# Routed attention: chosen token rows gathered and added back by indirect DMA, from lists that max_index writes, in place of one-hot matmuls

**Profiler page.** One profiled execution on the slowest core, in us unless ns is written; L12 is line 12 of the kernel. 1 busy time (PEld: TensorE's weight loads), 2 busy tenths in 40 slices (PEclk: granted clock), 3 DMA queues, 4 the chain that ended last, 5 costly groups with the idle time before them and its releaser, 6 DMA issues. The chain is left out here.

```text
span 3097.8 us, 73081 instructions
## 1 busy us (share of the span) xinstructions
PE 2738.8 (88%) x24470; PEld 1839.9 (59%) x24470; DVE 2312.9 (75%) x6119; ACT 1827.4 (59%) x3759; POOL 1587.2 (51%) x1866
## 2 busy tenths in 40 slices
PE   7989998999589999999788899989988469999795
PEld 4777887687223333333377788868766335555663
DVE  5898776788488888888388877779976357777563
ACT  3777665555246666666577766645553148876531
POOL 1222323787446666765322233377755646564446
PEclk9999999999779999999899999999988659999797
DMA  4000000000223333332000000000044365654343
GB/s 114 3 0 1 0 1 1 1 0 0 75 66 81 84 76 80 75 84 63 15 1 0 1 1 1 1 1 0 0 102 126 57 158 143 147 141 120 93 141 40
DMA packets 156192, 161.99 MB, mean 52 GB/s; under 512 B 42064, under 2 KB 134480, under 8 KB 155344
## 3 DMA queue, kind: packets, MB, share of 16 engines
q1 hardware_dynamic: 146624, 150.97, 19.3%
q0 software_dynamic: 9216, 7.87, 2.0%
q10 hardware_dynamic: 144, 0.52, 0.1%
HBM read 83.37 MB, written 74.87 MB: 51 GB/s over the span
## 5 line engine op out<-in xcount | busy, mean ns | idle before, releaser
L1969 DVE CUSTOM_DVE_ANT_0 la_ps<-la_ps,la_tri 128x512 f32<-128x512 f32 (+3 forms) x1024 | 481.8, 514 | 100.1 <-PE la_ps L1496 92.7
L1773 ACT ACTIVATE la_prob<-la_ps 128x512 f32<-128x512 f32 x640 | 373.8, 601 | 247.5 <-PE la_ps L1507 240.7
L478 POOL TENSOR_TENSOR f2l_prob<-f2l_prob,f2l_rec 128x512 f32<-128x512 f32 x128 | 133.1, 1060 | 330.8 <-DVE f2l_rec L675 330.8
L478 POOL TENSOR_TENSOR f1l_prob<-f1l_prob,f1l_rec 128x512 f32<-128x512 f32 x128 | 133.0, 1060 | 327.0 <-DVE f1l_rec L675 327.0
L1496 PE MATMUL la_ps<-la_ks,la_qs 48*128 48x512 bf16 (+3 forms) x1024 | 259.1, 321 | 45.0 <-DVE la_mx L1969 28.0
L1363 POOL TENSOR_SCALAR_AFFINE_SELECT la_prob<-la_prob 128x512 f32<-128x512 f32 x256 | 159.4, 634 | 217.6 <-ACT la_prob L1773 217.3
L1507 PE MATMUL la_ps<-la_qs,la_ks 50*128 50x512 bf16 (+3 forms) x1024 | 244.4, 310 | 5.8 <-ACT la_prob L1773 2.0
L1967 DVE TENSOR_REDUCE ca_mx<-ca_ps 128x4 f32<-128x512 f32 x256 | 174.2, 687 | 96.5 <-PE ca_ps L1496 95.5
L1507 PEld LDWEIGHTS la_ps<-la_qs,la_ks 50*128 50x128 bf16 x1024 | 67.0, 94 | 235.4 <-ACT la_prob L1773 162.9
L1773 ACT ACTIVATE ca_prob<-ca_ps 128x512 f32<-128x512 f32 x256 | 152.1, 602 | 89.4 <-PE ca_ps L1507 89.2
L1539 PE MATMUL la_ps_o<-la_prob,la_v 128*32 128x512 f32 (+3 forms) x2048 | 199.8, 464 | 0.0
(11 more groups left out here) (541 smaller groups left out, 8013.0 us busy)
## 6 DMA issues: line engine op xcount, KB each, us to landing
stack_image<-la_parts SPq DMA_DIRECT2D x192, 128.0 KB, 2.4
stack_image<-ca_parts SPq DMA_DIRECT2D x192, 128.0 KB, 2.4
la_qs<-stack_image SPq DMA_DIRECT2D x64, 192.0 KB, 3.5
la_ks<-stack_image SPq DMA_DIRECT2D x64, 192.0 KB, 4.3
ca_qs<-stack_image SPq DMA_DIRECT2D x64, 192.0 KB, 3.4
ca_ks<-stack_image SPq DMA_DIRECT2D x64, 192.0 KB, 4.3
gather_table<-fw_wqkv SPq DMA_DIRECT2D x16, 256.0 KB, 2.3
gather_table<-m_pr SPq DMA_DIRECT2D x32, 128.0 KB, 2.2
```

Source lines behind the costliest of these rows:

```text
L478: nc.gpsimd.tensor_tensor(pr[:, g], pr[:, g], rc[:, g].rearrange("p (h o) -> p h o", o=1).broadcast_to([P, PAIRS, P]), ALU.mult).then_inc( ...
L1773: nc.scalar.activation(prob[q % 2][:, n], ps2[n % 2][:], ACT.Exp, scale=SM).then_inc(S["p_sb"], 1)
L1969: last = nc.vector.tensor_tensor_reduce(bank[:, col:col + width], bank[:, col:col + width], tri[:, T - width:T], 1.0, -BIG, ALU.add, ALU.m ...
```

**Starting point.**

| What | us |
|---|---|
| Time, median of 3 runs (3090.47 to 3094.25) | 3093.97 |
| Span of the profiled execution, first to last instruction | 3097.8 |
| Light attention, first and second call | 481.0 and 476.7 |
| Heavy attention, first and second call | 257.5 and 255.2 |
| PE busy over the span | 2738.8 (88%) |
| DVE busy | 2312.9 (75%) |
| ACT busy | 1827.4 (59%) |
| POOL busy | 1587.2 (51%) |

**Task.**

```python
light_out = light_local_attn(x, gamma_light, wq_light, wkv_light, wo_light)    # windows of 128 tokens, 8 heads of 64
scores_q, idx_q = route(x, q_routing_token, 128)       # 50 steps of coordinate descent, then top_k
scores_kv, idx_kv = route(x, kv_routing_token, 256)
routed_q = jnp.take_along_axis(x, idx_q[..., None], axis=1)
routed_kv = jnp.take_along_axis(x, idx_kv[..., None], axis=1)
routed_out = heavy_attn(routed_q, routed_kv, scores_kv, gamma_heavy, wq_heavy, wkv_heavy, wo_heavy)
heavy_out = jnp.zeros_like(x).at[jnp.arange(b)[:, None], idx_q].set(routed_out * scores_q[..., None])
return light_out + heavy_out
```

**Modification.**

- **Light attention** keeps its normalised inputs: SP stores each `xr` (now three tiles in turn) to DRAM rows, and each output `y` to DRAM too. The maker of `xr` waits for the store three windows back. The loops are written out as straight code.
- **Top-k**: `max_index` gives the places of the eight values, so masks, scan, ranks and the bf16 parts go. `largest` (the max of a round) moves from behind the reciprocal to behind the subtraction.
- **Heavy attention**: POOL issues three indirect gathers per batch (128 rows each) into `xs`, two batches ahead; the first two batches' gathers are issued at the end of light attention. PE turns the three tiles. One-hots, bf16 parts, gather and scatter matmuls go. DVE scales the result by its weight; POOL issues an indirect DMA that adds the 128 rows to the stored `y`; SP loads the finished batch back into `y`, and the statistics follow one iteration later than before.
- The table `iota` and its load go.

```diff
 def light_attention(...):
-        xr = A.sb("xr", [P, C])
+        xr = [A.sb(f"xr{n}", [P, C]) for n in range(XR)]     # XR = 3
...
-            for i in range(-1, VB):
-                body(i, i % VB, 0 if i == D0 else None, None)
-            with eng.Fori(1, D1 // VB) as k:
...
+            for i in range(-1, NT + 3):
+                descent = max(0, 2 * (i - D0) - 1) if D0 <= i < D1 else None
+                body(i, i % VB, descent, i - D1 if D1 <= i < E0 else None)
...
         def _(sp):
...
             if consts is not None:
                 load_expert_constants(sp, w, consts, const_in)
+            for j in range(NT + 5):
+                if j < NT:
+                    sp.wait_ge(xr_ready, j + 1)
+                    sp.dma_start(route["rows"][j // TPB].rearrange(TILES, p=P)[:, j % TPB], xr[j % XR][:]).then_inc(xr_stored[j % XR], 16)
+                if j >= 5:
+                    k = j - 5
+                    sp.wait_ge(y_ready, k + 1)
+                    sp.dma_start(route["out"][k // TPB].rearrange(TILES, p=P)[:, k % TPB], y[:, k]).then_inc(y_stored, 16)
+            sp.wait_ge(y_stored, 16 * NT)
...
         def _(pool):
...
+                if at(i, NT + 2):
+                    pool.wait_ge(rows_sb, 1)
...
+                    for b in range(2):
+                        gather_rows(nc, route, b)
...
         def _(dve):
             def make_xr(j):
+                if past(j, XR):
+                    dve.wait_ge(xr_stored[j % XR], 16 * (j // XR))
...
+            def largest(r):
+                dve.wait_ge(work_ready, r + 1)
+                nc.vector.nop(nofuse=True)
+                nc.vector.max(vals[:, r], work[:]).then_inc(top_ready, 1)
...
+                if r is not None and past(r, 1):
+                    largest(r)
...
                     dve.wait_ge(top_ready, r + 1)
                     nc.vector.nop(nofuse=True)
-                    nc.vector.match_replace(work[:], top[:], work[:], -1.0).then_inc(work_ready, 1)
+                    nc.vector.max_index(places[:, r], vals[:, r], work[:])
+                    nc.vector.match_replace(work[:], vals[:, r], work[:], -1.0).then_inc(work_ready, 1)
...
-                    ch.step(nc.vector.tensor_tensor_scan(rank[:], ones[:], mask[:], 0.0, ALU.mult, ALU.add))
...
+def gather_rows(nc, route, b):
+
+    for c, column in ((0, b), (1, KV0 + b), (2, KV0 + b)):
+        nc.gpsimd.indirect_dma_start(out=route["xs"][b % 2][:, c, :], out_offset=None, in_=route["rows"][b][:, :],
+                                     in_offset=bass.IndirectOffsetOnAxis(ap=route["index"][:, max(0, c - 1), column:column + 1], axis=0))\
+            .then_inc(route["gathered"][b % 2], 16)
...
 def heavy_attention(...):
...
+        def _(sp):
+            for b in range(B):
+                sp.wait_ge(scattered[b % 2], 16 * (b // 2 + 1))
+                sp.dma_start(y[:, TPB * b:TPB * b + TPB], route["out"][b].rearrange(TILES, p=P)).then_inc(y_in[b % 2], 16)
...
         def _(pool):
+            for b in range(B):
+                if b + 2 < B:
+                    pool.wait_ge(S["xs_ps"], b + 1)
+                    gather_rows(nc, route, b + 2)
+                pool.wait_ge(S["f_sb"], b + 1)
+                nc.gpsimd.indirect_dma_start(out=route["out"][b][:, :], out_offset=bass.IndirectOffsetOnAxis(ap=index[:, 0, b:b + 1], axis=0),
+                                             in_=routed[b % 2][:, :], in_offset=None, compute_op=ALU.add,
+                                             bounds_check=T - 1, oob_is_err=True).then_inc(scattered[b % 2], 16)
...
         def _(pe):
...
                 if live(i, -1):
-                    pe.wait_ge(S["sel_ready"], i + 2)
-                    pe.wait_ge(S["xp_ready"], i + 2)
+                    pe.wait_ge(gathered[(i + 1) % 2], 48 * ((i + 1) // 2 + 1))
...
-                            nc.tensor.matmul(ps4[:, 0:NS], xp[:, k, j], sel[:, j], start=k == 0 and j == 0,
-                                             stop=k == 2 and j == TPB - 1)
...
+                    for c in range(3):
+                        last = nc.tensor.transpose(ps4[:, c * P:(c + 1) * P], xs[(i + 1) % 2][:, c], ident[:])
+                    last.then_inc(S["xs_ps"], 1)
                     pe.wait_ge(S["xs_sb"], i + 2)
+                    if i >= 1:
+                        pe.wait_ge(S["f_sb"], i)
...
         def _(dve):
...
+                    nc.vector.tensor_scalar(routed[b % 2][:], ps5[:, 0:C], weight[:, 0, b:b + 1], 0.5, ALU.mult, ALU.mult)\
+                        .then_inc(S["f_sb"], 1)
...
+                if live(i, 2):
+                    dve.wait_ge(y_in[(i - 2) % 2], 16 * ((i - 2) // 2 + 1))
+                    nc.vector.nop(nofuse=True)
+                    tile_stats(nc, stats, y, TPB * (i - 2))
```

More of the change, by code:

```diff
@@ L372, in light_attention @@
         lsum = A.sb("lsum", [ROWS, 1])
-        scores = A.sb("scores", [ROWS, T])
         work = A.sb("work", [ROWS, T])
[L376 to L382, removed]
+        vals = A.sb("vals", [ROWS, NKV // 8, 8])
+        places = A.sb("places", [ROWS, NKV // 8, 8], U32)
+        place = A.sb("place", [ROWS, NKV])
+        one_minus = A.sb("one_minus", [ROWS, NKV])
+        weight = A.sb("weight", [ROWS, NKV])
         hraw = A.sb("hraw", [P, 3 * HID])
@@ L462, in _ @@
                 load_expert_constants(sp, w, consts, const_in)
+            for j in range(NT + 5):
[7 more added lines that the diff above has]
+            sp.wait_ge(y_stored, 16 * NT)
+            for n in range(XR):
+                sp.wait_ge(xr_stored[n], 16 * len(range(n, NT, XR)))
+            if consts is not None:
                 sp.wait_ge(const_in, 16 * EXPERT_CONSTANTS)
@@ L543, in body @@
                     pe.wait_ge(qk_sb, NT)
-                    pe.wait_ge(rank_ready, 1)
+                    pe.wait_ge(place_ready, 1)
                     pe.wait_ge(weight_ready, 1)
-                    for k, rows in enumerate((rank, weight)):
-                        for j in range(TPB):
+                    for k, rows in enumerate((place, weight)):
+                        for j in range(2):
                             last = nc.tensor.transpose(ps_rows[:, k, j], rows[:, j * P:(j + 1) * P], ident[0:ROWS, 0:ROWS])
@@ L815, in _, with prob_turn @@
         @block.tensor
         def _(pe):
-            def body(i):
+            def prob_turn(i, n):
+                pe.wait_ge(S["norm_ready"], 2 * i + 1 + n)
+                for s in range(2):
+                    for p in range(PH):
+                        for c in range(2):
+                            last = nc.tensor.transpose(ps_s[n][:, s, p, c * P:(c + 1) * P], prob[:, n, s, p, c * P:(c + 1) * P],
+                                                       ident[:])
+                last.then_inc(S["pT_ps"], 1)
@@ L818, in body @@
+            for i in range(-1, B + 1):
                 if live(i):
```

356 lines of the change are left out of this document (106 added, 250 removed).

**Predicted.** PE was taken as the bound, without idle time in heavy attention and top-k windows. Terms 43.7 + 9.7 + 6.1 - 7.8 - 4.0 + 3.2 + 0.4 = 51.3 off 3093.97 gave 3042.7 us; range 3030 to 3092.

**After the run.** The kernel now needs 1.6% less time.

The changed kernel takes **3046.44 us** (median of 4 runs, 3039.35 to 3048.54), the kernel before 3092.22 in the runs beside it (median of 4, 3085.86 to 3094.25). The ratio is 0.9839, 95% interval 0.9818 to 0.986: 43 to 56 us less. On record were 3042.7 us, a range of 3030 to 3092 and 0.81 for faster. The profiled execution of after is the run of 3039.35, with a span of 3037.6. Its 60.2 us under the span of before are not all the change's: about 12 come from stages that the change doesn't touch. The attention that follows f1's took 737.5 us before (795.23 to 1532.7) and 732.1 after (775.78 to 1507.9), the experts 817.5 and 811.2; over all profiles of this study these two stages, with the same code, lie between 732.1 and 742.0, and between 806.8 and 818.8. So I settle by stages, and not by spans.

What follows compares the result with a forecast made beforehand.

Steps and rivals of the forecast that it cites:

- 28 steady heavy batches: Heavy attention, both calls: period falls from 14.70 to 13.14 us, Q bound by the copy of xsT; gain 43.7 us.
- start of heavy, f1: First heavy batches of f1: gathers issued earlier, no wait for POOL's one-hots, second scores at 561.5; gain 9.7 us.
- start of heavy, f2: First heavy batches of f2: six gathers end at 2019.1, second scores at 2043.5 in place of 2049.62; gain 6.1 us.
- ends of heavy: Last heavy batch: scatter and load back of y have no iteration to hide behind; loss 3.9 per call, 7.8 us.
- light attention, f1: Light attention of the first call: loss of 4.0 at xr of window 3, part gained back at the seams; -2.4 us.
- light attention, f2: Light attention of the second call: masks and scan go at the seams, no loss from SP's loads; gain 1.6 us.
- 0.4 for the load: Ahead of the routing: the load of iota goes; gain 0.4 us.
- the stall of f1: First light windows of f1: DVE waits for a store that SP issues behind its constants; loss 4.0 us, once.
- the 3.2 for masks and scan: Seams of light attention: the scan's 1.17 us and an estimated 0.4 for masks go in each call; gain 3.2 us.
- The clock: Rival, heavy attention: clock falls behind PE's gaps, 3090 us, no measurable change, chance 0.15; slower, 3138 at twice the piece, 0.05.
- max_index was not dear: Rival, top-k windows: max_index takes 1.25 us and DVE's loop exceeds PE's period, +25, 3068 us; chance 0.10.
- The third rival: Heavy attention: POOL's indirect DMA issue takes longer beside DVE's work, past a 10.2 us cover; 3143 or about 3130 us; chance 0.06.

Runs made afterwards that it cites:

- Experiments 1: The changed kernel with ACT's copy of xsT behind two exponentials of a batch, not four: heavy period 12.57 us (13.25 in the changed kernel), one time 3021.43 us.
- experiment 2: The changed kernel with transposes ahead of the projection, the copy ahead of all exponentials, Q in the transposes' bank: heavy period 11.98 us, one time 2996.28 us.
- Experiment 3: The changed kernel with SP's 26 loads of constants issued one by one behind the stores of xr, not all ahead of them: one time 3033.29 us.
- Experiment 4: The kernel before with only light attention's loops written out as straight code: 3075.65 us against 3104.84, ratio 0.9912.
- experiment 7: Five variants of the changed kernel: gathers twice (3128.83 us), three extra behind or ahead (mean periods 15.86 to 16.07), three delayed by memsets (3093.45 us), one extra (period 13.25).
- experiment 5: The changed kernel with max_index done twice in each top-k round: window period 6.92 us, not 6.83; light attention 3.2 and 3.4 us longer per call.
- the twelve kernels: All kernels of the study with the indirect gathers, the changed one among them: P·V's signal came late in 130 batches, 0.01 us behind P·V in 182.
- the five kernels with late signals: The changed kernel with gathers twice, three extra behind, three extra ahead, three delayed by memsets, or one extra: P·V's signal 0.29 to 3.30 us late in 130 batches.

**Why the prediction was right, and where it was not.**

| Step | forecast, us gained | measured by stages |
|---|---|---|
| 28 steady heavy batches | 43.7 | 40.6 (14.70 to 13.25) |
| start of heavy, f1 | 9.7 | 10.5 (last light row to second scores: 36.0 to 25.5) |
| start of heavy, f2 | 6.1 | 5.4 (34.2 to 28.8) |
| ends of heavy | -7.8 | -8.9 (projection to next stage: 6.2 to 10.7 and 10.6) |
| light attention, f1 | -2.4 | -7.5 |
| light attention, f2 | +1.6 | +8.5 |
| sum | 50.9 and 0.4 for the load | 48.6 |

**The steady batch** went by its own steps: Q bound by the copy, PE idle ahead of it, at the forecast place to 0.01 us. Experiments 1 and 2 show it as the cause, since moving the copy alone moved the period. The term is 3.1 us too large by the 0.1 per batch between Q and the next scores.

**The light terms** were mis-sized in two places that cancel by luck. The first is the stall of f1, put at 4.0 and measured at 11: the row at 73.34 in the earlier trace rows was read as the xr of window 3, but xr is made two windows ahead, and the xr of window 3 is the one a period earlier, at 67.61. So the wait was twice as long (9.85), and PE came out of its pause at half its pace (granted clock 0.50 from 77 to 86 us); the first output row is 11.0 us late. Experiment 3 gives it all back. The second is the sentence that straight code has the engines' same order and so costs nothing: the order is the same, but the loops took time of their own, in the descent above all (7.70 and 7.80 us a window before, 7.51 after). Experiment 4 puts it at 16.0 over both calls, more than all that light attention gained beside the stall (12.0). Of the 3.2 for masks and scan 2.0 can be seen: the two windows of each call in which they stood take 7.3 us in experiment 4 and 6.83 in the changed kernel. It is lost again in the first window of the top-k, 8.92 us now and 7.66 in experiment 4.

**Starts and ends** hold to about 1 us each; the ends are dearer because the statistics come 4.1 us later, not 3.9, and the next stage starts 1.2 us behind them, where it was 0.9.

**The rivals.** The clock did not fall in the gaps of 1.5 us: 1.00 in both stretches. It did behind the gap of 3.27 us in experiment 7. max_index was not dear, 0.68, and experiment 5 shows that the bound of 1.25 would have cost next to nothing. The 25 us on record for it do not follow from its own row either: DVE had 1.18 us to spare, and 1.25 is 0.07 over that, not 0.4. The third rival had the wrong price and, as it stands, a wrong place: the cover of POOL's work was put at 10.2 us by the time at which the transposes ask for the rows. It ends far sooner. POOL's work of a batch in the changed kernel is 6.6 us (2.53 + 1.27 + 2 x 0.95, and 0.30 each between); its last packets end 0.6 us ahead of P·V's end (646.34, 646.92), a fourth gather still costs nothing, and six cost 2.7 us per batch, half clock included, and so more than the whole gain. The chance of 0.06 was too low for a margin of that kind.

That rival's own mechanism is there, small. The scatter takes 2.53 us in a batch and 1.56 at the end of f1 (above): in a batch it starts at 651.86, while DVE's normalisation (two inputs from SBUF, 651.67 to 652.89) runs, and is longer by just the rest of it. Over the twelve kernels a scatter's issue lasts 1.44 to 1.59 us plus what was left of DVE's instruction at its start. Where it started ahead of DVE it was not held (experiment 2):

```profile
652.32 1.61 POOL L793 DMA_INDIRECT light_out<-f1h_routed,f_index  x1 [6.57 <-DVE f1h_routed L947]
652.42 1.23 DVE L931 TENSOR_TENSOR f1h_prob<-f1h_prob,f1h_rec 128x1024 f32<-128x1024 f32 x1
```

The Trainium skill ("SBUF - State Buffer", "SBUF: two separate sides") has the port that DVE and GpSimd share as a lock that whoever starts first keeps for the whole instruction, for a DVE instruction with two SBUF inputs only against a GpSimd instruction that reads SBUF. These rows agree for the scatter that comes second; DVE, coming second here, was not held (1.23 us, as ever), and no run shows what of the scatter's issue needs the port.

**What stays open** is why P·V's signal is late when gathers are under way at its end. Shown is that it is, with three, four and six gathers, whether or not anyone waits for the rows, and that it doesn't wait for the last of their packets. Not shown is what it waits for, nor why earlier signals of the same batch pass while gathers are under way. The ends of matmuls are modelled in these profiles, and each of the five kernels with late signals ran once, in the profiled execution; so the trace doesn't tell whether the signals alone were late, or recording had a part in it.

**What to carry to other kernels.**

When PE is full and an edit takes work from it, look for the chain that ends next (here row maxima, exponentials, copy) in a place where its engines are idle: the first batch of before gave 4.99 us, and it was right to a hundredth. Slots, stores and loads of a queue count from the row that truly waits: name the buffer of each row before pricing its stall. Writing hardware loops out as straight code is a change of its own, and worth a run by itself; and where POOL gathers beside a full PE, keep the gathers clear of the hand-over from PE to the other engines, and not only ahead of their own reader.

**What the runs showed of the hardware that I had not expected.**

- Semaphore signals of PE were given 0.3 to 3.3 us after its matmuls where indirect gathers of POOL were still under way at the end of P·V (experiment 7), and not always with the end of a gather. Three gathers that ended 0.6 us before the end of P·V cost nothing; the same three some 3.5 us later cost 1.6 us per batch, a part of it at half clock.
- A scatter's issue lasted 1.55 to 2.55 us, by what was left of DVE's running instruction when it started; DVE, starting second, was not held.
- Hardware loops cost 0.2 to 0.3 us per window of the descent in light attention (7.70 and 7.80 us with them, 7.51 without).
